# Four biases as one-row products on TensorE, value and query copies on ScalarE, and a scaled minimum in the CoPE attention

## The chip, the cores and the metric

The kernel runs on one core of one Trainium2 chip. A core has a matrix engine (TensorE, PE in the profile; its weight loads are listed as PEld), a vector engine (VectorE, DVE), a scalar engine (ScalarE, ACT), a general engine (GpSimd, POOL) and SyncE (SP), which here only issues DMAs. The on-chip memories are SBUF and PSUM; PSUM is addressed as eight banks, `k.bank[0]` to `k.bank[7]`, of 128 partitions by 512 f32 values. The metric is the device time of one execution in microseconds (us), smaller is better.

## The reference

The input is `x` and a context of 16 batch elements, each 256 tokens by 256 features, with 16 heads of 16 features. For each element four residual blocks follow each other:

```
x = x + tanh(g_xattn[0]) * CoPE(layernorm(x), ctx, ctx)        # ... @ Wo + bo
x = x + tanh(g_ffn[0])   * MoE(layernorm(x))                   # 8 routed experts, top 2, and a shared one
x = x + tanh(g_xattn[1]) * cross(layernorm(x), ctx)            # ... @ w_out + b_out
x = x + tanh(g_ffn[1])   * gated(layernorm(x))                 # q = x@Wq+bq, v = x@Wv+bv, ...
```

The first block is the costly one. For every head and every query it takes the sigmoid of the logits, sums it from the right end of the row (a scan), caps the sums, and interpolates the head's position logits at the resulting fractional positions. These are added to the logits, and a softmax over the 256 keys and the product with the values follow:

```
gates = sigmoid(attn_logits)
pos = minimum(flip(cumsum(flip(gates))), npos_max - 1)
scores = softmax(logits + interpolated position logits)        # logits = QK/sqrt(16)
```

In the gated attention the queries are divided by their norm over a head, so the sum of their squares must be known before they can be used.

## The kernel before

One batch element is cut into 2 tiles of 128 tokens (`NT`), and its 256 features into 2 chunks of 128 (`NC`). After a preamble that loads and transposes the weights, 17 passes run. Pass 0 does only the CoPE attention of element 0, called the core. Fifteen loop passes (one body, run 15 times) do the core of element i and, woven into it, everything else of element i-1, called the side: the tail of the CoPE attention (output projection and residual), the MoE block with 9 experts, the cross attention and the gated attention. A last pass does the side of element 15 alone. A pass ends with a barrier of all engines (`zero`).

Each engine runs its own instruction stream in order, and the engines wait for each other at named semaphores. The core goes through 19 slots, one for each of the 16 heads and three to drain. The side is a generator per engine; after each core step of a slot the engine takes as many pieces of it (`next(side)`) as the tables `PIECES` and `FIRST` say. So the order of all instructions is fixed when the kernel is written.

One head of the core goes through this chain. TensorE multiplies queries and keys; ScalarE turns the product into gates (L453, L456) and keeps the scores (L462); VectorE scans them (L564), takes the whole parts (L568, L573), makes six masks (L587) and moves the table of position logits with them (L595); ScalarE copies the result (`slope`, L506); GpSimd multiplies and adds (`steps` L524, `partial` L525, L531, L535); VectorE scans `steps` into `z` (L613), adds `partial` and takes the maximum of each row in one custom instruction per tile (L619, which writes `rowmax`), and multiplies the maximum by -1/4, which is -1/sqrt(16), into `negmax` (L623). ScalarE takes the exponential (L480), with `negmax` as its bias and 1/4 as its scale. TensorE transposes it, ScalarE copies it back, TensorE multiplies it with the values.

The places that the change touches on the side are these. The output projections of the tail and of the cross attention are `token_projection` (L240: four f32 products of 128 rows by 128 by 256 columns into one bank, two instruction records each in the trace); VectorE then runs `add_to_x`, a multiply-add with tanh of the gate (L903) and the addition of a bias row that the preamble has copied to 128 partitions and multiplied by the same tanh (L904). In the gated attention TensorE makes queries (L240), keys (L231) and values (L240), in this order; VectorE adds the query bias (L1068), squares (L1070), sums (L1071), then finishes the keys (L264, after ScalarE's first part in L256) and adds the value bias while it moves the values out of PSUM (L1078). In the cross attention VectorE only copies the values (L1081). GpSimd makes the reciprocal norm (`rnorm`, L789) from L1071's sums.

## Time and profile before

| what | value |
|---|---|
| time, median of 3 runs | 5771.4 us (5771.39 to 5775.52) |
| the profiled execution | 5773.57 us |
| its span, first to last instruction | 5771.9 us |
| mean granted TensorE clock | 0.743 of full speed |
| VectorE busy | 4218.0 us, 73% of the span, 9386 instructions |
| TensorE busy | 3578.8 us, 62%, 21126 instructions |
| ScalarE busy | 2278.9 us, 39%, 5185 instructions |
| GpSimd busy | 1396.0 us, 24%, 1125 instructions |
| DMA | 41.52 MB, 7 GB/s over the span |

Busy shares are means over the whole span. The trace gives for each instruction when it began, how long it took, and what ended the idle time of its engine just before it. The granted clock is the share of full speed that TensorE was given in a stretch; it has two levels, 0.5 (1.2 GHz) and 1.0 (2.4 GHz), and a number between the two is a mean over a stretch that holds both. Where rows are printed with their shapes, "128x512" is partitions by elements, and "x8" after a row is the number of instructions merged into it; the time of a merged row runs from the first start to the last end.

### The profile page before, as it was taken

Reading aid. Unit: us, or ns where it says so; the run is one execution under the profiler, and the core shown is the slowest. Engines: PE = TensorE matmul, PEld = TensorE weight load, DVE = VectorE, ACT = ScalarE, POOL = GpSimd, SP = SyncE. Lnnn points to the kernel's source line nnn. Section 1 sums busy time; section 2 is a strip of 40 time slices with the busy share of each in tenths; the row PEclk is TensorE's granted clock in tenths of the full one; section 3 lists DMA queues with packets and bytes.
Section 4 is the critical chain, followed back from the end, with each engine's and each line's share of the span. In section 5 each row is a group of like instructions: output and inputs, shape, how many; then the busy total and the mean of one; then the engine's idle time right before and its main releaser. Section 6 shows DMA issues by size and latency. Waiting matters only on the chain. (4 is left out here: it accounts for less than half of the span.)

```text
span 5771.9 us, 65004 instructions
## 1 busy us (share of the span) xinstructions
PE 3578.8 (62%) x21126; PEld 2247.6 (39%) x21126; DVE 4218.0 (73%) x9386; ACT 2278.9 (39%) x5185; POOL 1396.0 (24%) x1125
## 2 busy tenths in 40 slices
PE   3356576666657566565665656566575665766676
PEld 3133352433425344352433425334352433524353
DVE  3878597685967858598685977858688585977853
ACT  2434344343434434344343443434344343443432
POOL 0422223131222312223122221312223131231210
PEclk7577786877778677786876877777786776867777
DMA  3000000000000000000000000000000000000000
GB/s 114 0 8 1 10 1 1 10 1 10 1 9 1 1 10 1 10 1 1 10 1 10 1 2 9 1 10 1 10 1 1 10 1 10 1 1 10 1 6 2
DMA packets 42742, 41.52 MB, mean 7 GB/s; under 512 B 6469, under 2 KB 42343, under 8 KB 42361
## 3 DMA queue, kind: packets, MB, share of 16 engines
q1 hardware_dynamic: 33144, 28.46, 1.6%
q10 hardware_dynamic: 9216, 8.39, 0.5%
q8 instruction: 189, 3.10, 0.2%
q14 instruction: 193, 1.57, 0.1%
HBM read 32.64 MB, written 4.19 MB: 6 GB/s over the span
## 5 line engine op out<-in xcount | busy, mean ns | idle before, releaser
L675 PE MATMUL banks<-xn,w 128*128 128x256 f16 x6912 | 947.6, 303 | 249.8 <-ACT h L746 249.8
L595 DVE COPY_PREDICATED banks<-masks,banks 128x448 f32<-128x448 int16 (+5 forms) x1536 | 1031.0, 671 | 81.1 <-PE banks L390 26.1
L524 POOL TENSOR_TENSOR steps<-slope,rises 128x512 f32<-128x512 f32 x256 | 295.4, 1154 | 2775.4 <-DVE masks L587 2355.7
L675 PEld LDWEIGHTS banks<-xn,w 128*128 128x128 f16 x6912 | 736.7, 109 | 444.9 <-ACT h L746 274.4
L480 ACT ACTIVATE core_prob<-z,negmax 128x256 f32<-128x256 f32 x512 | 255.4, 502 | 610.3 <-DVE negmax L623 610.3
L564 DVE TENSOR_TENSOR_SCAN c<-gate,cap 128x514 f32<-128x514 f32 x256 | 323.5, 1264 | 177.6 <-ACT gate L456 177.6
L531 POOL TENSOR_TENSOR neg_rest<-shift,c 128x512 f32<-128x512 bf16 x256 | 295.4, 1154 | 464.0 <-DVE masks L587 423.4
L1103 DVE TENSOR_REDUCE row_negmax<-banks 128x2 f32<-128x512 f32 x512 | 337.8, 687 | 74.1 <-PE banks L294 60.4
L294 PE MATMUL banks<-h,eg_eth 64*128 64x256 f16 x1024 | 280.1, 404 | 177.1 <-DVE row_negmax L1103 163.9
L688 PE MATMUL banks<-w,a 128*128 128x256 f32 x1152 | 302.6, 410 | 105.4 <-DVE o L850 66.4
L535 POOL TENSOR_TENSOR partial<-partial,core_scores 128x512 f32<-128x512 f32 x256 | 366.0, 1430 | 1.3
L308 PE MATMUL banks<-core_pT,core_v 128*32 128x256 f32 x1024 | 359.0, 488 | 0.0
L613 DVE TENSOR_TENSOR_SCAN z<-keep,steps 128x512 f32<-128x512 bf16 x256 | 328.8, 1284 | 37.7 <-POOL steps L524 35.6
L587 DVE TENSOR_SCALAR masks<-shift 128x512 int16<-128x512 int16 x1536 | 336.4, 289 | 7.7
L525 POOL TENSOR_TENSOR partial<-slope,neg_rest 128x512 f32<-128x512 f32 x256 | 324.0, 1266 | 0.0
L462 ACT ACTIVATE core_scores<-banks,core_offset 128x256 f32<-128x256 f32 x512 | 211.9, 464 | 248.8 <-POOL partial L535 248.0
L218 PE MATMUL banks<-ident,core_prob 128*128 128x128 f32 x1024 | 217.5, 351 | 129.2 <-ACT core_prob L480 129.2
L746 ACT ACTIVATE h<-banks,b 128x256 f32<-128x256 f32 x576 | 237.8, 464 | 130.6 <-PE banks L675 130.6
L218 PE MATMUL banks<-ident,xn 128*128 128x128 f32 x192 | 53.1, 431 | 381.1 <-DVE xn L204 381.1
L823 DVE SCALAR_TENSOR_TENSOR u<-banks,b,h 128x256 f32<-128x256 f32 x576 | 250.7, 477 | 51.8 <-PE banks L675 51.8
L974 PE MATMUL banks<-eg_eth,h 64*128 64x256 f16 x1024 | 230.1, 324 | 83.0 <-ACT more_pT L1040 43.4
L688 PEld LDWEIGHTS banks<-w,a 128*128 128x128 f32 x1152 | 224.1, 205 | 146.8 <-DVE a L844 70.6
(255 smaller groups left out, 6891.3 us busy)
## 6 DMA issues: line engine op xcount, KB each, us to landing
stage<-in_L_ffn_w SPq DMA_DIRECT2D x16, 512.0 KB, 5.4
z<-in_ctx ACTq DMA_DIRECT2D x32, 128.0 KB, 2.7
core_pT<-in_x ACTq DMA_DIRECT2D x32, 128.0 KB, 3.0
u<-in_ctx SPq DMA_DIRECT2D x32, 128.0 KB
x<-in_x SPq DMA_DIRECT2D x32, 128.0 KB
out<-x SPq DMA_DIRECT2D x32, 128.0 KB, 1.7
stage<-in_L_ffn_w SPq DMA_DIRECT2D x8, 256.0 KB, 7.0
stage<-in_L_ffn_sw SPq DMA_DIRECT2D x2, 512.0 KB, 4.5
```

The costliest lines, as they stand in the source:

```text
L308: last = nc.tensor.matmul(bank[rows, group * S:(group + 1) * S], v[:, c, h * width:h * width + 32], pT[:, c, :], start=(c == 0), stop=(c = ...
L524: nc.gpsimd.tensor_tensor(k.steps[:], k.slope[:], k.rises[:, h % 2], ALU.mult).then_inc(sem["core_steps"], 1)
L525: nc.gpsimd.tensor_tensor(k.partial[:], k.slope[:], k.neg_rest[:], ALU.mult).then_inc(sem["core_steps"], 1)
L531: nc.gpsimd.tensor_tensor(k.neg_rest[:], k.shift16[:], k.c[:, :, 0:S], ALU.subtract)\
L535: nc.gpsimd.tensor_tensor(k.partial[:], k.partial[:], k.core_scores[:, h % 2], ALU.add)\
L564: step(nc.vector.tensor_tensor_scan(k.c[:].rearrange(flat)[:, ::-1], k.gate[:].rearrange(flat)[:, ::-1], k.cap[:].rearrange(flat)[:, ::-1] ...
L587: last = nc.vector.tensor_scalar(k.masks[:, n], k.shift[:, :, 0:S], b, None, ALU.bitwise_and)
L595: move = nc.vector.copy_predicated(tab[:, :, 0:S - b], k.masks[:, n, :, 0:S - b], tab[:, :, b:S])
L613: summed = step(nc.vector.tensor_tensor_scan(z.rearrange(flat)[:, ::-1], k.keep[:].rearrange(flat)[:, ::-1], k.steps[:].rearrange(flat)[:, ...
L675: last = nc.tensor.matmul(k.bank[bank][:, f * S:(f + 1) * S], w[:, e, a, c, par, f * P:(f + 1) * P], k.x_parts[:, b, c, :], start=(n == 0) ...
L688: last = nc.tensor.matmul(k.bank[7][:, t * D:(t + 1) * D], k.a[:, e % 2, f, t * P:(t + 1) * P], k.w2[:, e, f, :], start=(f == 0), stop=(f ...
L1103: nc.vector.tensor_reduce(k.row_negmax[:, :, h], k.bank[6 + h % 2][:].rearrange("p (t s) -> p t s", t=NT), axis=AX.X, op=ALU.max, negate=T ...
```

## The change

1. `token_projection` takes an optional bias. After the two products of each token tile it adds one more product with a single row: a 1 by 128 row of ones (one value read 128 times) against a 1 by 256 bias row. Four projections of a side use it: the tail's and the cross attention's output, and the gated attention's values and queries. The bias rows lie on partitions 0, 32, 64 and 96 of one tile.
2. VectorE no longer adds these biases: L904 (twice a side), L1068 and L1078 go. The residual's bias is now in PSUM before the multiplication by tanh, so the rows are no longer scaled in the preamble. The values of the gated and of the cross attention are copied out of PSUM by ScalarE (`values`), and so are the gated queries, with a new semaphore `q_copied` for which VectorE waits before it squares.
3. L619 multiplies the sum by -1/4 and takes the minimum, straight into `negmax`; L623 goes, and so does the tile `rowmax`. `z` now holds the scores times -1/4, so the exponential's scale is -1. The semaphore `core_z_ready` counts both tiles of a head.
4. In the preamble four bias loads to 128 partitions become loads of one row, and five small VectorE instructions are fewer or smaller.

The diff, without the declarations and the preamble:

```diff
-def token_projection(nc, w, src, bank):
+def token_projection(nc, w, src, bank, bias=None):
     for t in range(NT):
         for c in range(NC):
             last = nc.tensor.matmul(bank[:, t * D:(t + 1) * D], src[:, c, t * P:(t + 1) * P], w[:, c, :],
-                                    start=(c == 0), stop=(c == NC - 1))
+                                    start=(c == 0), stop=(bias is None and c == NC - 1))
+        if bias is not None:
+            one, row = bias
+            last = nc.tensor.matmul(bank[:, t * D:(t + 1) * D], one, row, start=False, stop=True)
     return last
...
-            act.wait_ge(sem["core_z_ready"], h + 1)
+            act.wait_ge(sem["core_z_ready"], NT * (h + 1))
...
-                                     bias=k.negmax[:, h % 2, t:t + 1], scale=INV_SQRT_HD,
+                                     bias=k.negmax[:, h % 2, t:t + 1], scale=-1.0,
...
-                largest = step(nc.vector.tensor_tensor_reduce(
-                    out=z[:, t, :], in0=z[:, t, :], in1=k.partial[:, t, :], scale=1.0,
-                    scalar=-3e38, op0=ALU.add, op1=ALU.max, accum_out=k.rowmax[:, t:t + 1]), wait=False)
-            dve.wait_ge(sem["dve_core"], largest)
-            nc.vector.tensor_scalar(k.negmax[:, h % 2], k.rowmax[:], -INV_SQRT_HD, None, ALU.mult)\
-                .then_inc(sem["core_z_ready"], 1)
-            dve.wait_ge(sem["core_z_ready"], h + 1)
+                nc.vector.tensor_tensor_reduce(
+                    out=z[:, t, :], in0=z[:, t, :], in1=k.partial[:, t, :], scale=-INV_SQRT_HD,
+                    scalar=3e38, op0=ALU.add, op1=ALU.min, accum_out=k.negmax[:, h % 2, t:t + 1])\
+                    .then_inc(sem["core_z_ready"], 1)
+            dve.wait_ge(sem["core_z_ready"], NT * (h + 1))
...
-    token_projection(nc, k.wo_cope, k.oT, k.bank[6]).then_inc(sem["tail_y_done"], 1)
+    token_projection(nc, k.wo_cope, k.oT, k.bank[6], k.bo_cope).then_inc(sem["tail_y_done"], 1)
...
-def add_to_x(nc, k, step, bank, scale, bias_row):
+def add_to_x(nc, k, step, bank, scale):
     x = k.norm.x
     step(nc.vector.scalar_tensor_tensor(whole(x), bank[:], scale, whole(x), ALU.mult, ALU.add))
-    step(nc.vector.tensor_tensor(x[:], x[:], bias_row[:].unsqueeze(1).broadcast_to([P, NT, D]), ALU.add))
...
+    def values():
+        act.wait_ge(sem[p + "v_psum"], 1)
+        nc.scalar.activation(k.v_heads, k.bank[6][:].rearrange("p (t h d) -> p t h d", t=NT, h=H), ACT.Copy)\
+            .then_inc(sem[p + "v_ready"], 1)
+
     if kind == "cross":
         keys()
+        values()
     act.wait_ge(sem[p + "xT_psum"], 1)
     nc.scalar.activation(whole(k.norm.xT), k.bank[4][:], ACT.Copy).then_inc(sem[p + "xT_ready"], 1)
     yield
     if kind == "gated":
+        act.wait_ge(sem[p + "q_psum"], 1)
+        nc.scalar.activation(whole(k.qn), k.bank[7][:], ACT.Copy).then_inc(sem[p + "q_copied"], 1)
         keys()
+        values()
...
-        dve.wait_ge(sem[p + "q_psum"], 1)
+        dve.wait_ge(sem[p + "q_copied"], 1)
         q = whole(k.qn)
-        step(nc.vector.tensor_tensor(k.qn, k.bank[7][:].rearrange("p (t n) -> p t n", t=NT),
-                                     w.bq[:].unsqueeze(1).broadcast_to([P, NT, D]), ALU.add))
         step(nc.vector.tensor_tensor(whole(k.qsq), q, q, ALU.mult))
...
-    dve.wait_ge(sem[p + "v_psum"], 1)
-    v = k.bank[6][:].rearrange("p (t h d) -> p t h d", t=NT, h=H)
-    if kind == "gated":
-        last = nc.vector.tensor_tensor(k.v_heads, v, w.bv[:].rearrange("p (h d) -> p h d", h=H).unsqueeze(1)
-                                       .broadcast_to([P, NT, H, HD]), ALU.add)
-    else:
-        last = nc.vector.tensor_copy(k.v_heads, v)
-    last.then_inc(sem[p + "v_ready"], 1)
```

Three places show how the streams change. In these rows the line numbers of the changed kernel are some lines higher than before for the same code. The first is TensorE at the tail of the CoPE attention: `wo_cope,h` are the output projection's products, `slope,select` the stacking of the core's queries. Before:

```order
L218 MATMUL banks<-ident,o 128x128 [waits tail_o_ready]
L218 MATMUL banks<-ident,o 128x128 x3
L240 MATMUL banks<-wo_cope,h 128x256 [waits tail_oT_ready]
L240 MATMUL banks<-wo_cope,h 128x256 x3
L273 MATMUL banks<-slope,select 128x256 [waits core_offset_ready,core_q_second]
L273 MATMUL banks<-slope,select 128x256 x7
```

and after:

```order
L218 MATMUL banks<-ident,o 128x128 [waits tail_o_ready]
L218 MATMUL banks<-ident,o 128x128 x3
L240 MATMUL banks<-wo_cope,h 128x256 [waits tail_oT_ready]
L240 MATMUL banks<-wo_cope,h 128x256
L244 MATMUL banks<-rows,one 128x256
L240 MATMUL banks<-wo_cope,h 128x256 x2
L244 MATMUL banks<-rows,one 128x256
L276 MATMUL banks<-slope,select 128x256 [waits core_offset_ready,core_q_second]
L276 MATMUL banks<-slope,select 128x256 x7
```

The two one-row products (`rows,one`) stand ahead of the stacking of the core's queries, on the same engine.

The second is VectorE in the gated attention's stretch, up to the end of the head that surrounds it; `u` holds the queries, `a` the keys' parts. Before:

```order
L1068 TENSOR_TENSOR u<-banks,bq_gated 128x512 [waits gated_q_psum]
L1070 TENSOR_TENSOR u<-u 128x512 [waits dve_side]
L1071 TENSOR_REDUCE sumsq<-u 128x32 [waits dve_side]
L264 SCALAR_TENSOR_TENSOR a<-banks,bk_gated,a 128x256 [waits gated_k_first]
L264 SCALAR_TENSOR_TENSOR a<-banks,bk_gated,a 128x256
L1078 TENSOR_TENSOR v<-banks,bv_gated 128x2x16x16 [waits gated_v_psum]
L613 SCALAR_TENSOR_TENSOR z<-keep,steps 128x512 [waits core_exp,core_steps]
L619 ISA z,rowmax<-z,partial 128x256 [waits dve_core,core_partial]
L619 ISA rowmax 128x1
L619 ISA z,rowmax<-z,partial 128x256
L619 ISA rowmax 128x1
L623 TENSOR_SCALAR negmax<-rowmax 128x2 [waits dve_core]
```

and after:

```order
L1077 TENSOR_TENSOR u<-u 128x512 [waits gated_q_copied]
L1078 TENSOR_REDUCE sumsq<-u 128x32 [waits dve_side]
L267 SCALAR_TENSOR_TENSOR a<-banks,bk_gated,a 128x256 [waits gated_k_first]
L267 SCALAR_TENSOR_TENSOR a<-banks,bk_gated,a 128x256
L616 SCALAR_TENSOR_TENSOR z<-keep,steps 128x512 [waits core_exp,core_steps]
L622 ISA z,negmax<-z,partial 128x256 [waits dve_core,core_partial]
L622 ISA negmax 128x1
L622 ISA z,negmax<-z,partial 128x256
L622 ISA negmax 128x1
```

The bias additions and the scaling of the maximum are gone, and the squaring waits for ScalarE's copy of the queries where the addition waited for TensorE.

The third is ScalarE in the same stretch. Before:

```order
L492 ACTIVATE core_pT<-banks 128x512 [waits core_pv_done,core_pT_psum]
L256 ACTIVATE a<-banks,bk_gated 128x256 [waits gated_k_psum]
L256 ACTIVATE a<-banks,bk_gated 128x256
L506 ACTIVATE slope<-banks 128x512 [waits core_steps,core_moved]
L473 ACTIVATE shift<-shift 128x512 [waits core_rest,core_shift]
L480 ACTIVATE core_prob,core_sums<-z,negmax 128x256 [waits core_pT_psum,core_z_ready]
```

and after:

```order
L495 ACTIVATE core_pT<-banks 128x512 [waits core_pv_done,core_pT_psum]
L1022 ACTIVATE u<-banks 128x512 [waits gated_q_psum]
L259 ACTIVATE a<-banks,bk_gated 128x256 [waits gated_k_psum]
L259 ACTIVATE a<-banks,bk_gated 128x256
L1011 ACTIVATE v<-banks 128x2x16x16 [waits gated_v_psum]
L509 ACTIVATE slope<-banks 128x512 [waits core_steps,core_moved]
L476 ACTIVATE shift<-shift 128x512 [waits core_rest,core_shift]
L483 ACTIVATE core_prob,core_sums<-z,negmax 128x256 [waits core_pT_psum,core_z_ready]
```

The copy of the queries stands before the keys' first part, and the copy of the values stands before the core's `slope`, `shift` and exponential, which are behind it in the queue.

## Rows read from the trace of the kernel before

**Rows 1.** windows: start:end, length, busy us of each engine with its instructions, PEclk, DMA.

```profile
340.10:688.30 348.20, 219.82 (x1307) 137.99 (x1307) 260.46 (x574) 140.36 (x319) 87.19 (x69) 0.75 0.02 5
```

**Rows 2.** TensorE's timeline in two passes eight apart: values of the core, gated queries.

```profile
2086.01 2.76 PE L240 MATMUL banks<-wv_cope,core_prob 128*128 128x256 f32 x8
...
2341.26 0.79 PE L240 MATMUL banks<-wq_gated,xT 128*128 128x256 f32 x1
...
4872.13 2.35 PE L240 MATMUL banks<-wv_cope,core_prob 128*128 128x256 f32 x8
...
5126.65 0.79 PE L240 MATMUL banks<-wq_gated,xT 128*128 128x256 f32 x1
```

**Rows 3.** windows within two projections; PEclk is the third number from the end.

```profile
359.00:360.00 1.00, 1.00 (x4) 0.70 (x3) 0.00 (x0) 0.00 (x0) 0.00 (x0) 0.50 0.00 0
581.40:583.40 2.00, 2.00 (x10) 1.74 (x11) 0.01 (x1) 1.84 (x4) 0.42 (x1) 1.00 0.00 0
```

**Rows 4.** timeline, end of one head: start, us, engine, line, tiles [idle before].

```profile
474.50 0.08 DVE L619 DVE_READ_ACCUMULATOR2_ANT rowmax<- 128x1 f32 x1
474.62 0.17 DVE L623 TENSOR_SCALAR negmax<-rowmax 128x2 f32<-128x2 f32 x1
474.82 0.51 ACT L480 ACTIVATE core_prob<-z,negmax 128x256 f32<-128x256 f32 x1 [3.34 <-DVE negmax L623]
474.82 1.31 DVE L587 TENSOR_SCALAR masks<-shift 128x512 int16<-128x512 int16 x6
```

**Rows 5.** line 623: instructions (duration ns min/median/max), and who waited for it.

```profile
L623 DVE TENSOR_SCALAR negmax<-rowmax x256: 169/170/171, 173.8 to 5526.7; 128x2 f32<-128x2 f32 x128
...
  ACT core_prob L480: 610.3, 166
```

**Rows 6.** VectorE groups by line: xcount | busy us, mean ns | idle before.

```profile
L904 DVE TENSOR_TENSOR x<-x,bo_cope 128x512 f32<-128x512 f32 x16 | 11.1, 692 | 0.6
...
L1068 DVE TENSOR_TENSOR u<-banks,bq_gated 128x512 f32<-128x512 f32 x16 | 11.0, 685 | 5.7 <-PE banks L240 5.7
...
L1081 DVE COPY v<-banks 128x512 f32<-128x512 f32 x16 | 10.9, 680 | 0.0
```

**Rows 7.** timeline, the tail's output projection and the first scan of a pass.

```profile
357.00 3.62 PE L240 MATMUL banks<-wo_cope,h 128*128 128x256 f32 x8 [0.69 <-ACT h L732]
...
360.55 0.63 PE L273 MATMUL banks<-slope,select 32*128 32x256 f16 x8
360.65 0.75 DVE L903 SCALAR_TENSOR_TENSOR x<-banks,tanh_g,x 128x512 f32<-128x512 f32 x1 [6.24 <-PE banks L240]
...
365.60 1.23 DVE L564 TENSOR_TENSOR_SCAN c<-gate,cap 128x514 f32<-128x514 f32 x1 [3.47 <-ACT gate L456]
```

**Rows 8.** timeline of TensorE around the nine-row products of line 705.

```profile
5583.96 0.82 PE L675 MATMUL banks<-xn,w 128*128 128x256 f16 x6
5584.70 1.12 PE L705 MATMUL banks<-b,small 9*128 9x256 f32 x4
5585.76 0.61 PE L675 MATMUL banks<-xn,w 128*128 128x256 f16 x4
```

**Rows 9.** timeline, the cross attention's output projection.

```profile
581.36 1.99 PE L240 MATMUL banks<-wo_cross,h 128*128 128x256 f32 x8 [0.69 <-ACT h L1050]
...
583.39 0.75 DVE L903 SCALAR_TENSOR_TENSOR x<-banks,tanh_g,x 128x512 f32<-128x512 f32 x1 [2.12 <-PE banks L240]
```

**Rows 10.** line 1081, the copy of the cross values: who waited for it.

```profile
  PE banks L273: 20.5, 15
```

**Rows 11.** timeline, the gated attention's projections.

```profile
599.85 0.60 ACT L1012 ACTIVATE xT<-banks 128x512 f32<-128x512 f32 x1 [8.09 <-PE banks L218]
...
603.80 0.69 DVE L1068 TENSOR_TENSOR u<-banks,bq_gated 128x512 f32<-128x512 f32 x1
...
606.33 0.88 DVE L264 SCALAR_TENSOR_TENSOR a<-banks,bk_gated,a 128x256 f16<-128x256 f32 x2 [0.40 <-ACT a L256]
...
607.79 1.21 DVE L613 TENSOR_TENSOR_SCAN z<-keep,steps 128x512 f32<-128x512 bf16 x1
```

More of the change, by code:

```diff
@@ L92, with __init__ @@
 class Attention:
-    def __init__(self, wq, wk, wv, wo, bq, bk, bv, tbo):
+    def __init__(self, wq, wk, wv, wo, bq, bk, bv, bo=None, tbo=None):
         self.wq, self.wk, self.wv, self.wo = wq, wk, wv, wo
-        self.bq, self.bk, self.bv, self.tbo = bq, bk, bv, tbo
+        self.bq, self.bk, self.bv, self.bo, self.tbo = bq, bk, bv, bo, tbo
 def zero(nc, k):
@@ L805, in side_vector @@
     dve.wait_ge(sem["tail_y_done"], 1)
-    add_to_x(nc, k, step, k.bank[6], k.tanh_g[:, 0:1], k.bo_cope)
+    add_to_x(nc, k, step, k.bank[6], k.tanh_g[:, 0:1])
     yield
@@ L995, in attention_tensor @@
         last.then_inc(sem[p + "logits"], 1)
[L996 removed]
+    token_projection(nc, w.wo, k.oT, k.bank[7], w.bo).then_inc(sem[p + "y_done"], 1)
     yield
@@ L1130, in attention_vector @@
         dve.wait_ge(sem[p + "y_done"], 1)
-        add_to_x(nc, k, step, k.bank[7], k.tanh_g[:, 1:2], w.tbo)
+        add_to_x(nc, k, step, k.bank[7], k.tanh_g[:, 1:2])
         yield
@@ L1276, in build @@
         k.bk_gated = sb("bk_gated", [P, NC])
-        k.bo_cope = sb("bo_cope", [P, D])
-        k.bo_cross = sb("bo_cross", [P, D])
-        k.bq_gated = sb("bq_gated", [P, D])
-        k.bv_gated = sb("bv_gated", [P, D])
+        k.rows = sb("rows", [P, D])
+        k.one = sb("one", [P, 1])
+        row_at = lambda n: k.rows[32 * n:32 * n + 1, :]
+        k.bo_cope, k.bo_cross, k.bq_gated, k.bv_gated = ((k.one[32 * n:32 * n + 1, :].broadcast_to([1, P]), row_at(n))
+                                                         for n in range(4))
         k.bo_gated = sb("bo_gated", [P, D])
@@ L1359, in _ @@
                 nc.vector.memset(k.half[:], 0.5)
+                nc.vector.memset(k.one[:], 1.0)
                 nc.vector.memset(k.neghalf[:], -0.5)
@@ L1413, in build @@
         small += [(dst[:], row(src).broadcast_to([P, src.shape[0]]))
-                  for dst, src in ((k.bo_cope, bo0), (k.bo_cross, bo1),
-                                   (k.bq_gated, bq2), (k.bv_gated, bv2), (k.bo_gated, bp2),
-                                   (k.gate_b, gate_b))]
+                  for dst, src in ((k.bo_gated, bp2), (k.gate_b, gate_b))]
+        small += [(row_at(n), row(src)) for n, src in enumerate((bo0, bo1, bq2, bv2))]
         small += [(k.qe_row[:], query_emb.rearrange("h o d -> o (h d)").broadcast_to([P, D])),
@@ L1468, in _ @@
                 dve.wait_ge(sem["transposed"], 1)
-                for n, b in enumerate((k.bo_cope, k.bo_cross)):
-                    step(nc.vector.tensor_tensor(b[:], b[:], k.bank[n][:, 0:D], ALU.add))
-                for n, b in ((0, k.bo_cope), (1, k.bo_cross), (3, k.bo_gated)):
-                    nc.vector.tensor_scalar(b[:], b[:], k.tanh_g[:, n:n + 1], None, ALU.mult)
+                for n in range(2):
+                    step(nc.vector.tensor_tensor(row_at(n), row_at(n), k.bank[n][32 * n:32 * n + 1, 0:D], ALU.add))
+                nc.vector.tensor_scalar(k.bo_gated[:], k.bo_gated[:], k.tanh_g[:, 3:4], None, ALU.mult)
         zero(nc, k)
```

12 lines of the change are left out of this document (5 added, 7 removed).

## The prediction

> **What bounds the kernel now.** I read the page first, then the windows, one per pass, then the waits, then the timeline around each edited line. A loop pass takes 348.2 us, and in it VectorE is busy for 260.46 us, TensorE for 219.82, ScalarE for 140.36 and GpSimd for 87.19 [rows 1]. So VectorE is the busiest engine with three quarters, and still a quarter of the pass is time in which it waits: no engine bounds a pass alone. Work goes round from TensorE to ScalarE, VectorE and GpSimd and back, and an instruction is worth its time only where the next one in that round waits for it. So every edit has to be judged in its own place.
>
> The clock makes a second bound. In two passes that lie eight apart the core's values begin 2786.12 us apart (4872.13 less 2086.01), but the gated queries, some 255 us later in the same passes, begin only 2785.39 us apart (5126.65 less 2341.26) [rows 2]. The later pass has thus lost 0.73 us of its delay on the way, with the same instructions. Of this 0.41 us shows in the one burst of values: eight products take 2.76 us where they begin early and 2.35 us where they begin late [rows 2]. Both lie between the 1.99 us of eight such products where the granted clock is 1.00 (2.4 GHz) and the 3.62 us of a burst in which it is 0.50 (1.2 GHz) [rows 3, 7, 9]; the level rises inside the burst, and who comes earlier does more of it at the low level. A gain of a few tenths can therefore be taken back further on. I come to that below.
>
> **The scaling of the maximum.** The reading of the second maximum ends at 474.58 (474.50 and 0.08), L623 runs from 474.62 for 0.17 us, and both the next VectorE instruction and ScalarE's exponential begin at 474.82 [rows 4]. Without L623 they can begin about 0.04 us after the reading, at 474.62: 0.20 us a head, 16 heads a pass, 3.2 us. ScalarE's exponential ended its wait with L623 in 166 of 256 heads [rows 5]; counted only there it is 2.1 us. In the other heads VectorE's own next step still begins earlier, so I take 2.9 us, near the upper end. The bounds are 0, if every VectorE lead ends in a wait for someone else, and 3.2. The new form of L619 is not in this trace. It reads, adds and reduces as much as the old one, so I take no difference.
>
> **The other VectorE instructions.** L904 takes 0.692 us, L1068 0.685 and L1081 0.680 [rows 6]; L904 runs twice a side and L1078 is an addition of the same shape. That is about 3.44 us a side in five instructions, 55 us over 16 sides, and with L623's 256 times 0.170 us (43.5) [rows 5] some 98 us of VectorE time. What is on the path of it:
>
> Tail. VectorE idles 6.24 us before L903, and 3.47 us before the scan L564 at 365.60, which waits for ScalarE's gates [rows 7]. L903 ends at 361.40, and L904 would follow until about 362.1: it lies wholly in that wait, so its removal gives nothing. But the two one-row products stand on TensorE ahead of the stacking of the core's queries (360.55), from which the gates and the scan come. No product of one row is in the trace. The nearest are those of nine rows: four records in 1.12 us [rows 8], two products' worth. Half of eight 128-row records is 1.00 us at the high level [rows 9] and 1.81 in the slow burst of this place [rows 7]; rows do not make a product cheaper. So the cost is 1.0 to 1.8 us of path, and I take 1.3: the burst of 3.62 is shorter than twice 1.99, so its end, where the last product is added, is already at the high level. Should the products be hidden here, the pass would be 1.3 better, so the tail is the term to look at first.
>
> The nine-row products begin at 5584.70, before the 128-row product ahead of them has ended at 5584.78, and what follows begins at 5585.76, before they end at 5585.82 [rows 8]. So TensorE shows no gap where the number of rows changes; the most that could be one is the 0.12 us by which 1.12 exceeds 1.00. The Trainium skill, TensorEngine Tiling, section Key Properties, says that a change of tiling mode drains TensorE, which would speak against single rows between full ones; if one row between 128 is such a change, its rule would add up to 1.0 us a pass (eight products of one row a side at 0.12), and the trace here does not bear it out.
>
> Cross output. L903 at 583.39 waits for the eight products that end at 583.35, VectorE idle 2.12 us before it, at the high level [rows 3, 9]. The products add 1.0 and the missing L904 takes off 0.7: +0.3 (bounds 0 and +1.1, the latter at the low level).
>
> Cross values. TensorE waited for L1081 15 times for 20.5 us in all [rows 10], 1.4 us each, of which 0.68 is the copy itself. ScalarE, busy for 140.36 us of a pass [rows 1], has room for a copy; its own copies of this shape take 0.60 us [rows 11]. Freed are 0 to 0.7 us; I take 0.5, as the stage afterwards runs between TensorE and ScalarE.
>
> Gated. Before, the addition L1068 begins at 603.80, squaring and summing follow, then the keys' second part at 606.33, for which VectorE waited 0.40 us, L1078 behind it, and the core's scan L613 at 607.79 [rows 11]. After, the query products end about 1.0 us later, and ScalarE's copy takes 0.60 and a hand-over: squaring begins near 605.4. The keys come 1.0 us later too, so their second part begins at 607.3 and ends at 608.2, where L613 follows at once: +0.4 us, though two VectorE instructions of 0.7 us are gone. Behind the copy of the values, which waits for the last products (near 609.1), ScalarE queues the core's slope, shift and exponential, and GpSimd's steps wait for that slope; the exponential is late by some tenths as well. Bounds: -1.3, if both removed additions came off, and +1.4, if the bursts run at the low level. I take +0.4.
>
> **Sum.** A loop pass: -2.9 +1.3 +0.3 -0.5 +0.4 = -1.4 us, 15 times -21. Pass 0 has only the heads: -2.9. The last pass has no heads: +1.0 for tail, cross and gated. The preamble's smaller loads and instructions: 0 (from -1 to +0.5). In all -23 us. The profiled execution took 5773.57 us, 2.2 above the median of 5771.4; from the median I come to 5748, and forecast 5749 us.
>
> **The rivals.**
>
> More than the sum, by the clock. A lead that grows beyond what a split burst can take back passes through, and a projection that then falls wholly into a stretch at the high level takes 1.99 instead of 3.62 us: 1.6 us a pass, 24 us over 15 passes, for each such burst. One or two give 5725 to 5700 us. For it: several bursts of a pass are split, and more products are added to TensorE. Against it: an earlier burst is slower at first.
>
> The whole VectorE time. VectorE has the largest busy time of a pass [rows 1]; if every microsecond removed there came off, 98 us would go: 5673 us. Against it stand VectorE's idle 6.24, 3.47 and 2.12 us [rows 7, 9], in which the removed additions lie or after which new products come. The Trainium skill, Trace Analysis, section Identifying the Most-Contended Engine, says to optimise the engine with the highest occupancy first; by that rule alone one would expect this case.
>
> No change. The clock takes the lead back, as it took 0.73 us within a pass [rows 2]. Then only what is gained behind the gated queries stays; they begin 260 us into a pass of 348, so that is a quarter of the heads, 0.8 us, less the 0.4 of the gated stretch: -0.4 a pass, -6 in all, 5765 us. For it: the two passes of rows 2 show just this. Against it: the shift there was a few tenths, and I add up to -1.4 in each of 15 passes. Gaps of 0.12 us at eight one-row products a side would land here too: 1.0 us a pass, so -21 +15 in the loop, 5763 us.
>
> Slower. The bias products run at the low level where others wait for them: +1.8 in the tail, +1.1 in the cross output, +1.4 in the gated stretch, against 2.1 for L623 where only the waiting exponentials count: +2.2 a pass, 33 in all, 5804 us; with half of that 5788. It decides from the point where these three together cost more than L623 and the copy give, 2.6 to 3.4 us. For it: the tail's burst is at 0.50 already.
>
> The new custom instruction is slower. If one L619 took 0.1 us more, the two of a head would take back all of L623's 0.20, and the pass would be left with +1.5 us, about +22: 5794 us. Nothing in the trace speaks for it.
>
> **How the numbers follow.** A measurement of this kernel can tell 0.2%, 11.5 us, from no change. The forecast case (5727 to 5759) has 0.40, more by the clock 0.14, the whole VectorE time 0.03, no change 0.28 (of it 0.03 for the gaps), slower by products at the low level 0.12, the slower custom instruction 0.03. Faster is thus 0.57, same 0.28, slower 0.15. The range of 5705 to 5790 leaves out the whole VectorE time, a third of the clock's gain and the worse half of the slower case, about 0.15. The likeliest case's own range is 5727 to 5759.
>
> **What would show it.** In the profile after, the exponentials should begin about 0.04 us behind the reading of the second minimum; the one-row records should be 0.25 us apart at the high level, and the scan behind the tail 1 to 1.8 us later against the pass's first instruction; TensorE's wait for the cross values should be gone; squaring in the gated stretch should wait for ScalarE. The pass should take about 346.8 us. A pass of 348.2 us with earlier heads shows the clock taking the lead back; one of 345 or less shows bursts at the high level. The prediction is wrong if the minimum takes longer than the maximum did, or if the biases' cost is hidden or double.

## The result: 5904.7 us, 2.3% slower

The changed kernel takes 5904.66 us (5899.58 to 5908.73, 4 runs) against 5771.86 us (four runs; the 5771.4 above is the median of the first three). The ratio is 1.0228, 95% interval 1.0211 to 1.0246, some 133 us. The forecast was 5749 us, and the range ended at 5790.

VectorE did lose the work it was to lose. The first lines of the page after, the span and the busy times:

```profile
span 5899.8 us, 65227 instructions
...
PE 3859.9 (65%) x21382; PEld 2353.6 (40%) x21382; DVE 4120.0 (70%) x9049; ACT 2307.0 (39%) x5233; POOL 1395.3 (24%) x1125
```

VectorE is 98 us less busy (4218.0 before), as counted in the prediction. TensorE is 281 us busier (3578.8 before). Its new records make 129 us of that, so the rest is old products that take longer. The mean granted clock fell from 0.743 to 0.715. By passes, in the columns of [rows 1], the first two loop passes after:

```profile
334.30:688.90 354.60, 235.77 (x1323) 143.72 (x1323) 254.51 (x553) 142.25 (x322) 87.13 (x69) 0.72 0.02 5
688.90:1050.30 361.40, 242.88 (x1322) 147.13 (x1322) 254.11 (x552) 142.22 (x322) 87.18 (x69) 0.70 0.01 4
```

Every loop pass before took 347.5 to 348.8 us. Now they take 354.4 to 361.6, with the same instructions in each. The longer pass has the lower PEclk (last column but two) and the busier TensorE.

**The head's end** answers to [rows 4]; the timeline after:

```profile
471.04 0.08 DVE L622 DVE_READ_ACCUMULATOR2_ANT negmax<- 128x1 f32 x1
471.15 1.10 DVE L590 TENSOR_SCALAR masks<-shift 128x512 int16<-128x512 int16 x5
471.15 0.51 ACT L483 ACTIVATE core_prob<-z,negmax 128x256 f32<-128x256 f32 x1 [3.13 <-DVE negmax L622]
```

Both successors begin 0.03 us after the reading ends (471.12), where it was 0.24. And the minimum with its scale is as long as the maximum (columns: duration ns min/median/max), before and after:

```profile
L619 DVE CUSTOM_DVE_ANT_0 z<-z,partial x512: 418/424/427, 173.0 to 5526.2; 128x256 f32<-128x256 f32 x171
```

```profile
L622 DVE CUSTOM_DVE_ANT_0 z<-z,partial x512: 417/423/427, 170.3 to 5649.4; 128x256 f32<-128x256 f32 x171
```

**The tail** answers to [rows 7]; the timeline after, in the pass that begins at 334.27:

```profile
350.80 2.07 PE L240 MATMUL banks<-wo_cope,h 128*128 128x256 f32 x4 [0.69 <-ACT h L733]
352.81 0.50 PEld L244 LDWEIGHTS banks<-rows,one 1*128 1x128 f32 x2 [0.65 <-issue]
352.81 1.22 PE L244 MATMUL banks<-rows,one 1*128 1x256 f32 x2
353.95 1.35 PEld L240 LDWEIGHTS banks<-wo_cope,h 128*128 128x128 f32 x4 [0.65 <-issue]
353.95 2.08 PE L240 MATMUL banks<-wo_cope,h 128*128 128x256 f32 x4
...
355.96 1.22 PE L244 MATMUL banks<-rows,one 1*128 1x256 f32 x2
...
356.98 1.06 PE L276 MATMUL banks<-slope,select 32*128 32x256 f16 x8
...
363.10 1.23 DVE L567 TENSOR_TENSOR_SCAN c<-gate,cap 128x514 f32<-128x514 f32 x1 [5.13 <-ACT gate L459]
```

Read starts, not ends, since the records overlap: in [rows 7] eight full records start within 3.55 us (357.00 to 360.55), some 0.43 us apart, though each of them is 0.63 us long. Two one-row records from 352.81 to 353.95 take 1.14 us, where 0.43 each makes 0.85, and the four full ones behind them, 353.95 to 355.96, take 2.01 instead of 1.71. So each change between 128 rows and one costs 0.30 us: the interval across it takes some 0.56 and the one behind it 0.59 instead of 0.43. The weight loads show it as 0.65 us idle "issue". From the last one-row records to the stacking with its 32 rows it is 1.02 us (355.96 to 356.98), of which 0.16 belong to the change ahead, so this change costs nothing. From the first product to the scan it is 12.30 us, against 8.60 in [rows 7], 3.70 us more. Up to the stacking it is 6.18 us against 3.55, so 2.63 of the 3.70 lie in the burst: 1.71 are four more records at 0.43, the rest, some 0.9, its three changes of rows. The other 1.07 us lie behind it, at another level of the clock. Windows behind the burst, after, and in the kernel before from the stacking on (PEclk is the third number from the end):

```profile
357.80:361.20 3.40, 1.93 (x13) 0.50 0.00 0
361.20:364.60 3.40, 1.43 (x6) 0.50 0.00 0
```

```profile
360.60:364.00 3.40, 1.94 (x20) 1.00 0.00 0
```

Before, the stacking of the queries ran at the high level; after, at the low one, with the scan behind it late.

**The gated stretch** answers to [rows 11]; the timeline after:

```profile
603.58 1.13 PE L240 MATMUL banks<-wq_gated,xT 128*128 128x256 f32 x4
604.64 0.69 PE L244 MATMUL banks<-rows,one 1*128 1x256 f32 x2
...
605.38 0.60 ACT L1022 ACTIVATE u<-banks 128x512 f32<-128x512 f32 x1 [2.24 <-PE banks L244]
...
606.00 0.69 DVE L1077 TENSOR_TENSOR u<-u 128x512 f32<-128x512 f32 x1 [1.89 <-ACT u L1022]
...
608.17 0.87 DVE L267 SCALAR_TENSOR_TENSOR a<-banks,bk_gated,a 128x256 f16<-128x256 f32 x2 [0.75 <-ACT a L259]
...
608.96 1.21 DVE L616 TENSOR_TENSOR_SCAN z<-keep,steps 128x512 f32<-128x512 bf16 x1
```

VectorE now waits 1.89 us for ScalarE's copy, as the prediction had it.

**Where a pass loses time.** For this table each VectorE instruction of a loop pass is matched with the same one before; its start is counted from the pass's first VectorE instruction. The numbers are medians over the 15 loop passes, in us later (+) or earlier (-) than before. Biases alone, minimum alone and the tail alone are kernels of the next section.

| offset before, instruction | changed | biases alone | minimum alone | tail alone |
|---|---|---|---|---|
| 20.6, tail, L903 | +2.45 | +2.32 | -0.10 | +2.59 |
| 25.5, first scan, L564 | +3.34 | +3.21 | -0.01 | +3.48 |
| 222.1, masks late in the cross attention, L587 | +1.09 | +2.59 | -2.01 | +3.48 |
| 230.8, next scan, L564 | +3.24 | +2.56 | +0.09 | +3.48 |
| 243.3, cross output, L903 | +7.00 | +3.99 | +1.24 | +3.14 |
| 267.7, scan in the gated stretch, L613 | +8.43 | +3.87 | +1.85 | +3.44 |
| 335.5, end of the side, L1172 | +7.80 | +3.47 | -0.13 | +3.32 |

Up to 222 the changed kernel behaves as its parts add up: the tail costs 3.3 us, eleven heads give back 2.3. Then it loses 5.9 us in 21 us of the pass, in a stretch whose only edits are the two bias products of the cross output and the minimum of one head. The first 2.15 us of it are lost by the scan at 230.8, ahead of those products, and the minimum alone loses as much there (2.10).

### The profile page after: what moved, and what is told of

Its sections match the earlier page's. It is cut to its first block and busy times, and to the rows that moved or that the text cites. A ratio compares the mean times of both kernels' runs of the same rounds, so it can differ in the third digit from the quotient of the medians.

```text
span 5899.8 us, 65227 instructions
## 1 busy us (share of the span) xinstructions
PE 3859.9 (65%) x21382; PEld 2353.6 (40%) x21382; DVE 4120.0 (70%) x9049; ACT 2307.0 (39%) x5233; POOL 1395.3 (24%) x1125
## 5 line engine op out<-in xcount | busy, mean ns | idle before, releaser
L676 PE MATMUL banks<-xn,w 128*128 128x256 f16 x6912 | 974.8, 308 | 233.8 <-ACT h L747 233.8
L676 PEld LDWEIGHTS banks<-xn,w 128*128 128x128 f16 x6912 | 750.9, 111 | 441.8 <-ACT h L747 258.5
L311 PE MATMUL banks<-core_pT,core_v 128*32 128x256 f32 x1024 | 374.1, 505 | 0.0
L218 PE MATMUL banks<-ident,core_prob 128*128 128x128 f32 x1024 | 230.9, 367 | 120.8 <-ACT core_prob L483 120.8
L974 PE MATMUL banks<-eg_eth,h 64*128 64x256 f16 x1024 | 247.0, 350 | 82.5 <-ACT more_pT L1049 42.1
L495 ACT ACTIVATE core_pT<-banks 128x512 f32<-128x512 f32 x256 | 152.8, 597 | 365.7 <-PE banks L218 365.7
```

The source lines that it names most:

```text
L311: last = nc.tensor.matmul(bank[rows, group * S:(group + 1) * S], v[:, c, h * width:h * width + 32], pT[:, c, :], start=(c == 0), stop=(c = ...
L676: last = nc.tensor.matmul(k.bank[bank][:, f * S:(f + 1) * S], w[:, e, a, c, par, f * P:(f + 1) * P], k.x_parts[:, b, c, :], start=(n == 0) ...
```

## The experiments

**128 rows instead of one.** The bias row stands on all partitions and the constant is 1/128, so the products have 128 rows; otherwise the changed kernel.

```diff
-k.bo_cope, ... = ((k.one[32 * n:32 * n + 1, :].broadcast_to([1, P]), row_at(n)) ...)
+k.bo_cope = (k.one[:].broadcast_to([P, P]), bo_cope_tile[:])       # and so the other three
-nc.vector.memset(k.one[:], 1.0)
+nc.vector.memset(k.one[:], 1.0 / P)
```

> The whole change, but each bias product has 128 rows instead of one: 128 equal bias rows times 1/128, so that TensorE never changes its number of rows inside a projection. Theory A (the change between 128 and 1 row is what costs: in the changed kernel the starts next to such a change lie 0.56 and 0.59 us apart where 0.43 is usual, 0.30 us for each change at the low clock level): each of the four bursts gets about 0.9 to 1.2 us shorter, 3.5 to 5 us a pass, and the stretches at the high level around them come back: 5770 to 5830 us, mean granted clock above 0.73. Theory B (it is the additional products and copies themselves, whatever their rows): within 20 us of the changed kernel, 5885 to 5925 us, clock about 0.715.

Measured 5835.19 us (ratio to before 1.0111, 1.0094 to 1.0128), clock 0.729: 70 us less than with one row, but not as little as theory A allowed. So the single row is a large part of the loss, not all. It lies between the ranges of the two theories.

**The minimum alone**, all biases on VectorE as before.

> The kernel before with the scaled minimum alone (L623 gone, all biases on VectorE as before). If each head gives its 0.20 us and nobody takes it back: 16 heads, 3.2 us a pass, 5715 to 5725 us. If the clock takes most of a lead back within the pass: 5755 to 5770 us. If the new custom instruction is slower or the minimum lies hidden: 5770 to 5800 us.

Measured 5765.99 us (0.9984, 0.9975 to 0.9994), as expected for a clock that takes most of a lead back. VectorE's busy time fell from 260.4 to 257.7 us a pass, and most passes still take 348 us. Two passes of this kernel, the third column from the end again PEclk:

```profile
684.80:1033.10 348.30, 225.67 (x1306) 140.34 (x1306) 257.65 (x557) 140.79 (x319) 87.22 (x69) 0.73 0.02 5
...
1729.10:2074.70 345.60, 221.00 (x1306) 139.23 (x1306) 257.63 (x557) 140.60 (x319) 87.23 (x69) 0.75 0.02 5
```

In the pass with the higher clock the heads' gain comes out (345.6); in the other it is paid back, from 218 us of the pass on. The 18 us ahead of that place, and the 14 us behind it, first in the kernel before and then in this one, columns as above for TensorE alone:

```profile
888.30:906.30 18.00, 9.71 (x53) 0.50 0.01 1
906.30:920.30 14.00, 9.34 (x91) 0.98 0.00 0
```

```profile
884.80:902.80 18.00, 10.01 (x59) 0.50 0.00 1
902.80:916.80 14.00, 11.87 (x70) 0.50 0.00 1
```

TensorE had been busy for about as long, 9.71 and 10.01 us; before, the clock rose to the high level for nearly the whole stretch, here it stayed low. This is the one pass of fifteen that is low throughout; in ten others the mean over these 14 us is 0.74, and they lose 2.1 us between the masks at 222.1 and the scan at 230.8, where this one loses 4.6. The value products of the cross attention then take 1.94 us for sixteen instead of 1.07 (timelines at 913.60 here, at 915.58 before).

**The minimum and ScalarE's copy of the cross values.**

> As the scaled minimum alone, and ScalarE copies the cross values too (no bias product anywhere). If TensorE's wait for that copy (1.4 us a side) was worth what was predicted, 0.5 us a pass less than with the minimum alone, 8 us in all; if the stage is bound elsewhere, no difference beyond 3 us.

Measured 5777.85 us (1.0009, 0.9999 to 1.0018), 12 us more than without the copy. Neither expectation came. Its passes take 348 us, three of them 352; the 0.5 us of the prediction can't be seen in the time.

**The biases alone**, maximum and L623 as before.

> The whole change without the scaled minimum (maximum and L623 as before): the four biases as one-row products and ScalarE's copies. If the minimum gives 0.2 us a head in the changed kernel too, this takes 30 to 55 us longer than the changed kernel: 5935 to 5960 us. If the clock makes leads worthless, it takes the same as the changed kernel within 15 us.

Measured 5829.15 us (1.0096, 1.0079 to 1.0113): 75 us less than with the minimum. Neither expectation came: one had the sign wrong, the other expected no difference. An edit that makes the kernel before 8 us faster makes this one 75 us slower.

**128-row biases without the minimum.**

> 128-row bias products and ScalarE's copies, without the scaled minimum. With one-row products the minimum made the kernel 75 us slower (5904 against 5829). If this came from where the leads of the minimum put the cross attention's end against the granted clock (theory A, clock), it need not be so here: the products cost TensorE about 1.2 us in the tail and 0.3 to 0.6 at the two other places, a pass of 348.2 to 350 us, 5770 to 5800 us. If the minimum's instruction itself costs (theory B), this is 60 to 80 us faster than the 5835 us with the minimum, 5755 to 5775, and at the same time the minimum alone should have been slower, which it wasn't.

Measured 5777.72 us (1.0008, 0.9998 to 1.0017), as theory A had it. So:

| us | maximum and L623 | scaled minimum |
|---|---|---|
| biases on VectorE | 5772 (before) | 5766 |
| four products of 128 rows | 5778 | 5835 |
| four products of one row | 5829 | 5905 (changed) |

The single row costs 51 us without the minimum and 70 with it. The minimum costs 57 and 75 us as soon as biases stand on TensorE (with the copies on ScalarE that belong to them).

**Unread products, to keep TensorE at work.** Two products of 128x512 f16 after a head's scores, into a bank that nobody reads then: with the minimum in both loops of both attentions (112 a pass), with the minimum only in the second loop of the cross attention (24), and as a control in the kernel before.

```diff
         scores(nc, h, k.queries, k.keys, k.bank[6 + h % 2]).then_inc(sem[p + "scores"], 1)
+        unread(nc, k, k.bank[4], 2)       # second loop: after scoresT, h < 12, k.bank[5]
```

> The scaled minimum alone, and two products of 128 rows by 512 columns after each head's scores in the cross and the gated attention, into banks that nobody reads then. They only keep TensorE at work where it waits. Theory A (the lead of 2.0 us that the heads have built up by the cross attention's end is lost because the granted clock stays low from 218 to 232 us of the pass): the clock is high there again and earlier, the projections that follow run at the high level, the lead stays: 5690 to 5735 us, clock above 0.75. If the lead is lost to something else (a wait for ScalarE or a transfer), the additional products can only cost: 5775 to 5850 us.

> As the run before, with the unread products only in the second loop of the cross attention, 24 a pass. Theory A: the stretch at the cross attention's end comes back to the high level with little added elsewhere, 5710 to 5750 us. Otherwise 5766 to 5790 us.

> The kernel before with the same unread products as in the run with both loops, as a control. If the granted clock is a bound of the kernel before as well, this is faster than it, 5700 to 5760 us; the scaled minimum then gives its 3 us a pass on top of that, 40 us between the two runs. If the unread products only delay, 5780 to 5850 us.

Measured 6229.06 (1.0776), 5858.58 (1.0144) and 6171.58 us (1.0687). All three only delay, by more than any of the ranges. The control's clock rose from 0.743 to 0.760, and a pass still took 372 us. TensorE's idle time between short products is not room here: the unread products stand in its stream ahead of a head's next step. As a test of the clock these three say nothing.

**Filling the saved time again.** An unread 128x2 instruction ahead of the two minima, in the changed kernel and in the minimum alone:

```diff
+            nc.vector.tensor_scalar(k.unread[:], k.half2[:], -INV_SQRT_HD, None, ALU.mult)
             for t in range(NT):
                 nc.vector.tensor_tensor_reduce(
```

> The changed kernel with one instruction more: VectorE scales an unread 128x2 tile ahead of the two minima of every head, as long as L623 took (0.17 us, 256 times). Work and result are those of the changed kernel, only the time that the minimum had saved is filled again. Theory A (the 75 us between the biases alone and the biases with the minimum come from when the cross attention's end meets the granted clock): more work makes it faster, 5820 to 5840 us, mean clock above 0.735. Theory B (the new form of the custom instruction or the exponential's scale costs something): 5905 to 5950 us.

> The scaled minimum alone with the same unread instruction ahead of it, no bias change. Both theories that see the minimum's form as free: the kernel before again, 5768 to 5780 us, clock 0.74, and passes of 348.2 us with the same stretches at the low level as before. If the form costs: 5785 to 5820 us.

Measured 5901.76 (1.0217, 1.0200 to 1.0234) and 5811.87 us (1.0068, 1.0051 to 1.0084). Neither came back, and the second lies in the range of a form that costs, which spoke for theory B, until the trace of the second showed that the delay is not there:

```profile
469.62 0.17 DVE L621 TENSOR_SCALAR unread<-half 128x2 f32<-128x2 f32 x1
469.69 0.43 DVE L623 CUSTOM_DVE_ANT_0 z<-z,partial 128x256 f32<-128x256 f32 x1
```

The minimum starts 0.07 us after the unread instruction, not 0.17 or 0.20. VectorE overlaps the two, of which neither waits for the other. By 204 us of a pass the heads were still 0.5 us ahead of the kernel before, and by the cross output they were 2.9 us behind it.

So the same was done with a real dependency: the minimum goes into its own tile, and a copy at the place of L623, with its waits, makes `negmax`.

```diff
-                    scalar=3e38, op0=ALU.add, op1=ALU.min, accum_out=k.negmax[:, h % 2, t:t + 1])\
-                    .then_inc(sem["core_z_ready"], 1)
+                    scalar=3e38, op0=ALU.add, op1=ALU.min, accum_out=k.rowmin[:, t:t + 1]), wait=False)
+            dve.wait_ge(sem["dve_core"], largest)
+            nc.vector.tensor_scalar(k.negmax[:, h % 2], k.rowmin[:], 1.0, None, ALU.mult)\
+                .then_inc(sem["core_z_ready"], 1)
```

> The changed kernel, but the scaled minimum goes into a tile of its own and VectorE copies it to negmax in an instruction at the place of L623, behind the minima and with the same waits. The unread instruction of the earlier run overlapped its neighbours and delayed a head by 0.07 us only; this one fills the whole 0.20 us. Theory A (it is the time of the heads against the granted clock that makes the changed kernel 75 us slower than its biases alone): 5820 to 5840 us, as the biases alone. Theory B (scale, minimum and the exponential's scale cost something by themselves): 5890 to 5925 us.

> The same in the kernel before: scaled minimum, then a copy as long as L623, no bias change. Theory A: the kernel before, 5768 to 5780 us, with its low stretches. Theory B: 5800 us or more, as with the unread instruction (5812).

Measured 5840.53 (1.0124, 1.0108 to 1.0141) and 5772.60 us (1.0000, 0.9991 to 1.0010). With the time filled, the minimum alone is the kernel before, and the changed kernel is 64 us faster, within 12 us of its biases alone. So the form of the instruction, its scale and the exponential's scale cost nothing in the first and at most those 12 us in the second. What costs is that the 0.20 us a head are no longer filled; by which way they decide the level is a question of its own (below).

**One place each.** The tail's bias alone, and the other three alone, each with one row and with 128 rows.

> The kernel before with the tail's bias alone as two one-row products (L904 gone there), everything else as before. From the changed kernel's trace: the scan of the first head 3.2 to 3.7 us later in each pass, predicted were 1.3. If the tail is the term that was mis-sized and nothing takes it back: 5771 plus 50, 5815 to 5830 us, nearly all of the 57 us of all biases. If each bias costs its share: 5785 to 5800 us.

> The other half: the biases of the cross output, the gated queries and values as one-row products and ScalarE's copies, the tail's bias on VectorE as before, maximum and L623 as before. If the tail is the term that was mis-sized: within 12 us of the kernel before. If each bias costs its share, 5800 to 5815 us.

> The tail's bias alone, as 128-row products (maximum, L623 and all other biases as before). With one-row products this took 5823 us. If the change of the number of rows and the low level behind it are the cost (theory A), L903 comes about 1 us later in each pass and the passes are 348 to 349 us: 5768 to 5785. If any bias product in the tail costs a pass 3.4 us (theory B): 5815 to 5830.

> The biases of the cross output, the gated queries and values as 128-row products with ScalarE's copies, the tail as before. With one-row products 5842 us, with passes of 348 to 361 us. Theory A: fewer changes of rows, so passes of 348 to 349 us only, 5765 to 5785. Theory B (these places lose the high level with any product): passes of up to 361 us again, above 5800.

Measured: tail with one row 5823.41 (1.0086, 1.0070 to 1.0103), with 128 rows 5779.88 (1.0016, 1.0002 to 1.0029); the others with one row 5841.93 (1.0118, 1.0101 to 1.0135), with 128 rows 5779.33 (1.0010, 1.0001 to 1.0020). Three lie in the ranges expected; the others with one row lie above both the values expected. The ten runs of each 128-row kernel spread from 5768 to 5803 us. Both one-row kernels lose 44 to 63 us against their partners. Their losses don't add up: 50 and 68 us apart, 55 together.

In the tail the level of the clock is a large part of what one row costs more than 128. The burst of twelve records, and the microsecond behind it, in which the stacking runs, in one pass with one row and in one with 128 (windows for TensorE alone):

```profile
705.87:712.01 6.14, 6.14 (x12) 0.51 0.00 0
712.01:713.01 1.00, 1.00 (x9) 0.50 0.00 0
```

```profile
714.09:718.49 4.40, 4.40 (x13) 0.63 0.00 0
718.49:719.49 1.00, 0.61 (x9) 1.00 0.00 0
```

It is so in all 15 loop passes of each: 5.7 to 6.2 us and then 0.50 with one row, 4.2 to 4.5 us and then 1.00 with 128. Why the level does not rise with one row is not shown.

Without the tail, two neighbouring passes of one trace take 360.8 and 349.3 us with the same work:

```profile
1039.90:1400.70 360.80, 236.39 (x1318) 144.22 (x1318) 257.86 (x569) 142.00 (x322) 87.21 (x69) 0.71 0.02 4
1400.70:1750.00 349.30, 223.69 (x1319) 138.65 (x1319) 257.77 (x570) 142.02 (x322) 87.23 (x69) 0.75 0.02 5
```

And the stretches from 218 to 232 and from 245 to 275 us of each, the slow pass first:

```profile
1258.00:1272.00 14.00, 11.81 (x72) 0.50 0.00 0
1285.00:1315.00 30.00, 18.22 (x46) 0.50 0.00 0
```

```profile
1618.70:1632.70 14.00, 9.20 (x91) 0.99 0.00 0
1645.70:1675.70 30.00, 16.17 (x73) 0.77 0.00 1
```

VectorE, ScalarE and GpSimd do the same in both, to 0.1 us. TensorE's level differs, and with it 11.5 us; up to the masks at 222.1 the two are only 0.5 us apart (+0.34 and -0.16 against the kernel before). The changed kernel shows the slow picture too in its pass from 688.9, one of three that are low throughout the first stretch (nine of fifteen have 0.74), the biases alone the better one in theirs (0.87 and 0.77):

```profile
906.90:920.90 14.00, 11.80 (x76) 0.50 0.00 1
933.90:963.90 30.00, 18.09 (x47) 0.51 0.00 0
```

```profile
909.60:923.60 14.00, 11.15 (x101) 0.87 0.00 0
936.60:966.60 30.00, 17.65 (x71) 0.77 0.00 0
```

**More work at one place.** Unread VectorE products of 128x512 behind the cross attention's maxima, two in the changed kernel, three in the minimum alone:

```diff
+    if kind == "cross":
+        for _ in range(2):
+            step(nc.vector.tensor_tensor(whole(k.norm.xn), whole(k.norm.x), whole(k.norm.x), ALU.mult))
     dve.wait_ge(sem[p + "max_ready"], H)
```

> The changed kernel with two unread VectorE products of 128x512 (0.69 us each) once a pass, in the cross attention behind its maxima, where the heads' lead over the biases alone is 1.5 us. Theory A: the work behind it meets the granted clock as in the biases alone, and 1.4 us more work a pass makes the kernel faster, 5815 to 5850 us. Theory B, or if the place is another one: 5904 plus up to 22 us, 5900 to 5930.

> The scaled minimum alone with three such unread products at the same place (2.1 us, the lead there is 2.0). Theory A: the stretch from 218 to 232 us of the pass is at the high level again, and what the later heads gain (about 1 us a pass) stays or is taken back: 5750 to 5775 us, in spite of 2.1 us more work. Otherwise 5785 to 5800 us.

Measured 5873.30 (5852.73 to 5894.96; 1.0187, 1.0166 to 1.0207) and 5822.76 us (1.0075, 1.0055 to 1.0096). In the first, 1.4 us more work a pass made the kernel 31 us faster, though its four runs spread over 42 us; in its profiled execution, the fastest of them, most passes are at 351 to 352 us. That is theory A's sign with half of its size. The second contradicts it: at 210 us the minimum's lead was filled (-0.14 us), and the pass still lost 5.5 us by the cross output. So a lead at that place does not by itself decide the level.

The passes of all kernels without unread TensorE products say the same. The loss between the masks at 222.1 and the scan at 230.8 goes with the granted clock from 218 to 232 us of the pass: at most 0.5 us at 0.96 and above, 1.7 to 2.3 at 0.74, 3.9 to 4.1 at 0.62, 4.3 to 4.7 at 0.50. It does not go with the offset at the masks: at +0.31 one pass of the tail with 128 rows loses nothing and at +0.33 another 4.4 us, and with three products in the wait every pass loses 4.0 us at offsets from -0.80 to +0.09, where the 128-row biases without the minimum lose nothing. Which moment matters stays open.

## Why the prediction was wrong

**The heads' 0.20 us: right as a mechanism.** L623's slot went as worked out, and eleven heads gave 2.0 us by 222 us of the pass. Pass 0, which has only heads, took 205.1 us instead of 208.4: -3.4, predicted -2.9.

**The tail: mis-sized, and the first step that failed.** The prediction said "TensorE shows no gap where the number of rows changes" and took 1.3 us. Alone the tail's products cost 3.48 us at the first scan and still 3.32 at the pass's end, 50 us over 15 passes. I had read [rows 8] by ends: the last 128-row record seemed to run into the first nine-row one. By starts the same rows show the cost: the six records from 5583.96 to 5584.70 take 0.74 us, where 0.11 each makes 0.65, and the four nine-row ones from 5584.70 to 5585.76 take 1.06, where 0.21 each makes 0.85. The second slip was the level. The 1.3 came from "its end, where the last product is added, is already at the high level", read from the 3.62 us of [rows 7]; by starts those records lie 0.43 us apart to the last, so the products alone cost 1.7, and with the changes 2.6, as above. What the prediction did not count at all is that the stacking behind them then runs at 0.50 instead of 1.00. And the trace of before has a plain case beside [rows 7], which I left out, the load of the 32-row products behind the projection:

```profile
360.54 0.24 PEld L273 LDWEIGHTS banks<-slope,select 32*128 32x128 f16 x6 [0.65 <-issue]
```

The loss is 0.30 us a change at the low level and 0.2 at the high one (604.64 less 603.58 for four records in the gated stretch of the changed kernel: 1.06 instead of 0.85). The Trainium skill, TensorEngine Tiling, section Key Properties, says that changing the tiling mode drains TensorE; the prediction set this aside, and the losses at the changes from 128 rows agree with it. That a product of one row is such a change of mode is not shown by itself. With 128 rows the tail costs 0.94 us at L903, less than the 1.3 forecast for the products, and 0.05 by the pass's end.

**The clock: the right rival, with the wrong sign.** It stood in the prediction as something that takes a lead back, at worst to no change. For the minimum alone this is what happened; that its 5766 us is the 5765 of that rival is luck, since the rival was worked out for the whole change. But it can take more than the lead. In the kernels with biases the minimum adds 57 to 75 us. In the changed kernel the cross attention's end and the cross output behind it lie on the low level (`wo_cross` 611 ns a record, 422 in the biases alone, 408 before), the gated queries in part (588, against 536 in the biases alone); the gated values are as in the biases alone (393). This is the second step that failed: the term of -2.9 us a pass for the heads stands for some 46 us saved, and in the changed kernel the minimum cost 75. The slower rival, 5804 us at its worst, priced its products at 0.50 but kept every old product at its old level; the old ones cost more than the new here, 152 us of TensorE's 281.

**Cross output, gated, cross values.** In the biases alone, the cross output added 0.7 us behind the place of the removed L904 (from +2.56 to +3.26, counted as in the table; predicted 0.3) and the gated scan another 0.6 (to +3.87; predicted 0.4): right in kind. The copy of the cross values brought the keys' second part (L264) forward by 0.6 us, +2.66 to +2.07, and by the first row maxima (L1103), 12 us later, it was back at +2.67; nothing of the 0.5 predicted was left.

**VectorE's busy time: rightly not counted.** All 98 us went and the kernel got slower. The Trainium skill, Trace Analysis, section Identifying the Most-Contended Engine, says to optimise the engine with the highest occupancy first; the rival of 5673 us read it as if every microsecond removed there came off, and no run here bears that out.

The fastest version is the minimum alone, 5766 us, 0.16% below the kernel before. What decides when the level rises behind 218 us of a pass was not settled.

## What to carry to other kernels

Read what a product costs from start to start, and look at the weight loads' idle "issue" time: a product with another number of rows inside a projection costs its neighbours too, and where such a row must be added, filling it up to the full number of rows is cheaper. Where a trace shows the granted clock rising inside bursts that others wait for, a small edit can move more than its own time, in either direction, as 8 us faster and 75 us slower here: try each part of a change alone and in pairs before it is judged. A delay that is to test a theory must stand in a dependency; an independent instruction overlapped its neighbour here.

## What the runs showed that was not expected

- Two neighbouring passes with the same instructions differ by 11.5 us (360.8 and 349.3); what differs in the trace is TensorE's granted level, 0.50 against 0.99 behind 218 us of the pass.
- An accumulation of 128-row and one-row products into one bank loses 0.30 us at each change at the low level; from one row to 32 rows nothing is lost.
- VectorE starts a 128x256 custom instruction 0.07 us after an independent 128x2 one that takes 0.17 us.
- Unread TensorE products raise the mean clock (0.743 to 0.760) and still cost 24 us a pass.
